# First attention of a two-layer transformer stack: the rows of a batch loaded by two transfers or by four

## The diff under test

The first attention uses the load routine of the second. Each batch's `k_rows` slot and `q_rows` slot come by one transfer of 16 heads each (288 KB), not by two of 8 heads. The load waits for all four quarters of the shifted scores of the slot's former batch, and the scores wait once, for the whole batch.

```diff
-def load_half(sp, c, b, r, half):
-    heads, rows_in = slice(half * H // 2, (half + 1) * H // 2), c["rows_in"][half]
-    rows, queries = c["k_dram"][0, bass.ds(b, 1)], c["q_dram"][0, bass.ds(b, 1)]
-    first, many = half * H // 2 * P, H // 2 * P
-    sp.dma_start(c["k_rows"][0:PRODUCTS, r, heads].rearrange("p h t -> p (h t)"),
-                 bass.AP(tensor=rows.tensor, offset=rows.offset + first,
-                         ap=[[H * P, PARTS * DK], [DK * H * P, PARTS], [1, many]])).then_inc(rows_in[r], 16)
-    sp.dma_start(c["q_rows"][0:PRODUCTS, r, heads].rearrange("p h t -> p (h t)"),
-                 bass.AP(tensor=queries.tensor, offset=queries.offset + first,
-                         ap=[[H * P, PARTS * DK], [0, PARTS], [1, many]])).then_inc(rows_in[r], 16)
...
             for b in range(AHEAD):
-                for half in range(2):
-                    load_half(sp, c, b, b, half)
+                load_rows(sp, c, 0, b, b)
...
             def load(b):
-                r = b % SLOTS
-                if layer == 0:
-                    for half in range(2):
-                        wait(sp, shifted, (b - SLOTS) * NQ + (half + 1) * NQ // 2)
-                        load_half(sp, c, b, r, half)
-                else:
-                    wait(sp, shifted, (b - SLOTS + 1) * NQ)
-                    load_rows(sp, c, layer, b, r)
+                wait(sp, shifted, (b - SLOTS + 1) * NQ)
+                load_rows(sp, c, layer, b, b % SLOTS)
...
-                if layer == 0 and q % 2 == 0:
-                    wait(pe, c["rows_in"][q // 2][r], of_slot(b, 16 * n_loads))
-                if layer == 1 and q == 0:
-                    wait(pe, rows_in[r], of_slot(b, 16 * n_loads) + 16 * 2 * batches_of_slot(r))
+                if q == 0:
+                    wait(pe, rows_in[r], of_slot(b, 16 * n_loads))
```

## What the kernel has to compute

```python
x = x + _L0_xattn_ref(_layernorm(x), ctx, ctx, ...)     # here the change acts
x = x + _L0_ffn_ref(_layernorm(x), ...)                 # 8 experts, top 2
x = x + _L1_xattn_ref(_layernorm(x), ctx, ctx, ...)     # the same shapes, causal
x = x + _L1_ffn_ref(_layernorm(x), ...)                 # quantised feed-forward

# _L0_xattn_ref
q, k, v = (split_heads(z @ W.T + b) for ...)            # (16, 16 heads, 128, 8)
scores = einsum('bhqd,bhkd->bhqk', q, k) / sqrt(8)
probs = softmax(scores)
out = einsum('bhqk,bhkd->bhqd', probs, v)
return merge_heads(out) @ Wo.T + bo
```

## Where the time went without the edit

| | before |
|---|---|
| median of 3 executions | 407.09 us (404.39 to 407.43) |
| the profiled execution's own time | 402.55 us |
| its span | 400.8 us |
| PE busy | 339.3 us (85%) |
| DVE busy | 265.6 us (66%) |
| ACT busy | 218.4 us (54%) |
| POOL busy | 124.4 us (31%) |
| issues of half a batch, `k_rows` and `q_rows` | 32 + 32, 144.0 KB each |
| mean granted clock of TensorE | 0.943 |

### Its profile

How to read it: one execution, slowest core, us unless ns; L and a number is a source line. 1 busy time by engine, 2 the same in 40 slices (tenths; PEclk the granted TensorE clock), 3 DMA queues, 4 the chain that set the end, 5 groups by cost and what they waited for, 6 DMA issues and landing times.

```text
span 400.8 us, 9568 instructions
## 1 busy us (share of the span) xinstructions
PE 339.3 (85%) x3349; PEld 246.2 (61%) x3354; DVE 265.6 (66%) x729; ACT 218.4 (54%) x440; POOL 124.4 (31%) x195
## 2 busy tenths in 40 slices
PE   2585779999969999999999999868999999755754
PEld 0353658887743677767677776645777777523533
DVE  6676665989736644662534535476778999379894
ACT  2234346787846655444334343324666677767784
POOL 8525051153641111011010010113665656414232
PEclk9968598999998999999999999998999999987897
DMA  6648864445172003720161100023365430000111
GB/s 186 163 130 211 207 168 137 160 140 152 30 208 83 2 0 65 153 47 2 39 197 40 26 13 0 0 44 108 90 182 138 128 125 11 4 1 0 28 34 46
DMA packets 54103, 35.05 MB, mean 87 GB/s; under 512 B 38744, under 2 KB 46256, under 8 KB 54064
## 3 DMA queue, kind: packets, MB, share of 16 engines
q1 hardware_dynamic: 44032, 31.43, 28.8%
q10 hardware_dynamic: 10032, 3.10, 3.3%
HBM read 24.60 MB, written 9.44 MB: 85 GB/s over the span
## 4 chain that ended last, share of the span: by engine, by line
PE 58%; DVE 19%; DMA 6%; SPq 6%; ACT 5%; issue 4%; ACTq 1%; DVEq 0%
PE ps_h L1548 14%; PE ps_ym L1558 14%; DVE negs L1104 6%; PE ps_vn L1006 5%; PE ps_e L989 4%; PE ps_s L971 4%; DMA x_all<-in_x 3%; PE ps_s L967 2%; PE ps_oy L1044 2%; DMA q_rows<-q_dram 2%; SPq L136 2%; SPq L133 2%; DVE in_xh L393 1%; PE ps_oy L1034 1%; DVE gu L1811 1%
## 5 line engine op out<-in xcount | busy, mean ns | idle before, releaser
L1104 DVE TENSOR_REDUCE negs<-ps_s 128x8 f32<-128x1024 f32 x64 | 77.9, 1219 | 14.5 <-PE ps_s L971 13.9
L1177 ACT ACTIVATE probs<-ps_e 128x512 f32<-128x512 f32 x128 | 69.6, 595 | 19.5 <-PE ps_e L989 18.4
L1461 DVE SCALAR_TENSOR_TENSOR x_all<-ps_ym,c_g,x_all 128x128 f32 (+1 forms) x128 | 36.0, 344 | 63.2 <-PE ps_ym L1558 63.0
L1558 PEld LDWEIGHTS ps_ym<-w,hid 128*128 128x128 f32 x512 | 60.8, 192 | 9.2 <-issue 6.7
L1674 ACT ACTIVATE hid<-ps_h,b 128x512 f32<-128x512 f32 x64 | 43.2, 684 | 35.7 <-PE ps_h L1548 34.3
L1548 PE MATMUL ps_h<-tok_t,w 128*128 (+1 forms) x128 | 62.1, 608 | 0.3 <-ACT tok_t L1659 0.3
L1558 PE MATMUL ps_ym<-w,hid 128*128 128x128 f32 x512 | 62.2, 276 | 0.0
L971 PE MATMUL ps_s<-k_rows,q_rows 96*128 96x128 bf16 x512 | 47.5, 229 | 3.8 <-DVE rest L716 1.9
L989 PE MATMUL ps_e<-q_rows,k_rows 128*128 128x128 bf16 x512 | 44.5, 226 | 2.9 <-DMA q_rows<-neg_t 2.7
L971 PEld LDWEIGHTS ps_s<-k_rows,q_rows 96*128 96x128 bf16 x512 | 37.7, 103 | 13.4 <-issue 4.4
L989 PEld LDWEIGHTS ps_e<-q_rows,k_rows 128*128 128x128 bf16 x512 | 35.8, 102 | 7.7 <-DMA q_rows<-neg_t 3.0
(11 more groups left out here) (215 smaller groups left out, 545.0 us busy)
## 6 DMA issues: line engine op xcount, KB each, us to landing
k_rows<-k_dram SPq DMA_DIRECT2D x32, 144.0 KB
q_rows<-q_dram SPq DMA_DIRECT2D x32, 144.0 KB
k_rows<-k_dram SPq DMA_DIRECT2D x16, 288.0 KB
q_rows<-q_dram SPq DMA_DIRECT2D x16, 288.0 KB
k_dram<-parts SPq DMA_DIRECT2D x35, 128.0 KB, 2.7
w<-in_w SPq DMA_DIRECT2D x16, 128.0 KB, 2.7
q_dram<-parts SPq DMA_DIRECT2D x15, 128.0 KB, 2.2
q_dram<-parts ACTq DMA_DIRECT2D x9, 128.0 KB, 2.5
```

Source lines behind the costliest of these rows:

```text
L1104: dve.tensor_reduce(negs[:, b % 2, pair * PAIR:(pair + 1) * PAIR], ps_s[pair][:].rearrange("p n (h k) -> p (n h) k", h=HQ), AX_X, ALU.max, ...
L1177: act.activation(probs[:, s, q, :], ps_e[:, q % 2, :], ACT.Exp, scale=SCALE).then_inc(exp_done, 1)
L1461: dve.scalar_tensor_tensor(out=batch_of(x_all, g * G + j), in0=ps_y[:, e % 2, j * D:(j + 1) * D], scalar=c_g[:, j, e:e + 1], in1=batch_of( ...
L1558: last = pe.matmul(ps_y[:, e % 2, j * D:(j + 1) * D], hid[:, (e % 2) * M + m, j * P:(j + 1) * P], w2[:, e, m, :], start=(m == 0), stop=(m ...
```

## A guess before measuring

The prediction took SyncE's queue in the first attention as the bound, 4.12 us a batch against TensorE's 3.81. Gains of 3 us at the start and 2 us in steady steps gave 407.1 - 5 = 402.1 us, range 397.5 to 407.5 us.

## Measured

Run time went down by 1.2%.

| | before | after |
|---|---|---|
| median, same chip | 404.75 us (402.91 to 407.43, 6 runs) | 401.26 us (398.9 to 405.95, 6 runs) |
| ratio | | 0.9882, 95% interval 0.9835 to 0.993 |
| the profiled execution's own time | 402.55 us | 400.22 us |
| its span | 400.8 us | 398.5 us |
| issues of `k_rows` and `q_rows` in the first attention | 64 of 144 KB | 32 of 288 KB |

The change makes the kernel 1.2% faster. The ratio leaves out executions over 1.5% above the fastest of the same kernel; two of the six of after are such ones, and therefore the medians, which keep all, stand only 0.9% apart.

What follows compares the result with a forecast made beforehand.

Steps and rivals of the forecast that it cites:

- the two terms of the sum: First attention: 3 us saved at the start and 2 us over nine steady steps, together 5 us.
- the queue is at its limit: First attention: SyncE's queue costs 4.12 us a batch, TensorE alone 3.81 us; the change takes about 1.6 us away.
- The start would give 3 us: Start of first attention: TensorE's waits of 1.05 and 1.65 us for laid maxima go, with some low-clock time; 3 us.
- The nine steady steps: First attention, later steps: TensorE sets the pace, at most 9 x 0.31 = 2.8 us gained, counted as 2.
- lag of 0.31 us a step: First attention, steady steps: the gain per step expected once TensorE, at 3.81 us, sets the pace instead of the queue.
- what is given up: First attention: each first half's early start; a whole load needs about 7.4 us, two steps are 7.6, a thin margin.
- the good microsecond later: First attention: 288 KB lands later than the half, steps take 4.4 us, kernel about 410.5; slower by over 1%: 0.14.
- the rest stays as it is: The other three blocks: nothing changes there, so they add nothing to the 5 us.

## Review

### Why the prediction was right

The prediction was 5 us less for the kernel, 407.1 - 5 = 402.1 us. Measured were 401.26 us after and a ratio of 0.9882 (0.9835 to 0.993), which is 4.8 us of 404.75; the medians lie 3.5 us apart. The size is right and so is the cause, but one of the two terms of the sum was reasoned wrongly, and that the absolute time fits within a microsecond is helped by luck: the kernel before turned out 2.3 us quicker than the 407.1 us that the prediction started from, and 5 us less than 404.75 would be 399.75 us.

The main cause of the gain is the time that SyncE's queue needs to issue transfers. Before, a batch of the first attention cost five issues of about 0.8 us each, 4.04 us when they follow each other without a gap, and TensorE moved at 4.05 us a step. So the queue had no time to spare, and what stores cost it at the start of the stage it could not make up: the layings of the maxima of batches 2 and 3 were issued 4.2 and 4.8 us after the maxima were ready, and TensorE waited. Whole loads cost three issues, 2.4 us, and the same layings were 1.6 us late and on time. The number that shows the cause: with two tiny transfers (32 bytes a row) added behind the whole loads of each batch the kernel is back at a ratio of 1.0007 (0.9974 to 1.004), while the same kernel without them has 0.9901 (0.9874 to 0.9929); in both, an addition of the output bias by GpSimd, which held VectorE up in some profiles, was cut into eight pieces.

- **That the queue is at its limit and that layings of maxima come late.** Right. In the profiled pair, TensorE's two waits of 1.05 and 1.65 us for laid maxima went, and the three steps from the turn of batch 2 to that of batch 5 took 14.10 us and not 17.71.
- **The start would give 3 us: both waits, and with them some time at a low clock.** Right, 3.6 us in the profiled pair. The two waits are 2.7 us of it. The clock is 1.4 us: just after the wait of 1.65 us, which left TensorE idle, its granted clock fell from 1.00 to 0.50, and the products up to the next turn took 4.28 us, against 2.86 us for the same products at 1.00 after the change. The first of the three steps was 0.6 us longer than before, which takes some back. The clock's part is not there in every execution: with half loads and the bias in pieces TensorE waited 1.21 and 1.33 us in the same places, and from 55 to 70 us the granted clock stayed at 1.00. Whole loads for the first six batches alone timed at 0.9914 (0.987 to 0.9959), 3.5 us of 404.55.
- **The nine steady steps would give 2 us.** Only the timed runs support it. Whole loads for the last ten batches alone timed at 0.9962 (0.9927 to 0.9997), 1.5 us. But the eight steps from turn 6 to turn 14 took 32.40 us before and 32.45 us after in the profiled pair, and after I had read that I expected no gain at all from this part. What was wrong is TensorE's pace in the sum: 3.81 us is its quickest step, not the mean. With the queue relieved the steps still took 4.06 us in the mean, since four of the eight take 4.26 to 4.29 us and end with a wait of 0.28 us for maxima that VectorE finishes late. The five issues of the kernel before take 4.04 us a batch where they follow each other without a gap. So there was no lag of 0.31 us a step to win, but a queue without slack, in which any lateness stays. How much of that is seen differs from execution to execution: with the bias in pieces the eight steps took 34.12 us with half loads, four of them with waits for laid maxima of 0.20 to 0.83 us, and 33.37 us with whole ones. That this is where the timed 1.5 us come from is my reading.
- **That nothing else is limited by what is given up.** Mostly right. A whole `q_rows` landed 4.59 us after its issue began, half of one after 4.40 us, so the whole load did not land the good microsecond later that would have made the kernel slower. Once, with the bias in pieces, TensorE waited 2.4 us for the rows of batch 4; in no other step of the changed kernel, with the bias in pieces or not, did it wait over 0.21 us for rows from 44 us on.
- **That the rest stays as it is.** Right for the work, but a single pair of profiles hides it. The lead was 5.04 us when the second attention began, 1.17 us of it from before the first scores and not shown to come from the change. It was 2.3 us at the end, since the start of the second attention took 22.69 us at a granted clock of 0.77, against 19.97 us at 0.91. In eight other kernels this stretch took 19.78 to 22.69 us without any tie to the loads.

Two things were tried against this account. Larger rows (4 KB for 2 KB) are not the reason, since with the two tiny transfers they are there and the gain is not, and the share of the DMA engines for a GB/s is the same (0.0033 and 0.0034). The Trainium skill's page "DMA: Bandwidth & Descriptors", section "Rules for kernel authors", says to coalesce many small transfers because under 64 KB one pays mostly overhead; the halves here had 144 KB, and what the runs show is a cost of the issuing queue. The same section notes that spreading transfers over issuing engines adds no bandwidth and only saves the sequencer's issue time; no run here moved the loads to another queue. Nor do two late layings seem to be the whole of it: with only those put forward, half loads kept and the bias in pieces, the kernel timed at 0.9962 (0.9932 to 0.9992), a gain of 0.4% against 1.0%, though the two intervals nearly touch. What stays open is how the gain divides between layings and rows that come late, since each follows from the same queue.

### What to carry to other kernels

Add up the issues of a queue for one step of the loop (number of transfers times the time of one issue) and hold the sum against the mean step of the bottleneck engine, over several steps and not the quickest one, even if the DMA engines are half idle. If the two are close, the queue cannot make up what it loses to stores or late starts: merge transfers first. Here an issue cost 0.76 to 0.81 us, with few exceptions, for 144 KB, 288 KB and 2.2 KB alike. Small transfers on which an engine waits, here 12 KB of maxima, suffer most, because they stand behind the large ones; and putting two of them forward helped there (15.02 against 16.08 us) and was lost again over the stage (69.70 against 69.33 us).

### What the runs showed of the hardware that was not expected

A VectorE operation on 128 x 16 numbers with two operands in SBUF, one of those that split the row maxima into their parts, takes 0.17 us elsewhere; it took 4.36 us when it started 0.2 us behind a GpSimd addition of 4.53 us (128 x 2048, SBUF in and out), and ended when that did. It happened in three of the ten profiles (whole loads for the first six batches, whole loads for the last ten, two layings forward), out of six with the bias added in one piece. A few tenths of a microsecond decide it: in the profile of the changed kernel that operation had ended at 51.41 us and the addition began at 52.11 us; the first operation of the next batch's split then took 0.75 us in place of 0.17, at the tail of the addition. VectorE's reductions to the maxima (line 1081), which read PSUM, took 1.205 to 1.226 us in all 64 cases of that profile, also beside it. The Trainium skill, "SBUF — State Buffer", section "Who interferes with whom", says that a VectorE instruction with two SBUF inputs contends with a GpSimd instruction that reads SBUF, that the order of issue decides which of two contending instructions blocks, and that reductions never contend on this chip. By that rule the held operation and the free reductions are what one should see, and the traces agree. With the addition cut into eight pieces of 0.73 us no such hold of over 1 us is seen in four profiles; in one an operation of the split that started 0.11 us behind a piece took 0.65 us and ended with it. The cut changed the time of the kernel before by nothing that can be measured (0.9997); how often that kernel is held at all is not known, since its one profile shows no long hold.

The granted clock at the start of the first attention also differs from execution to execution. From 45 to 50 us it was 0.50, the lower of the two levels (1.2 of 2.4 GHz), in the profiles before and after, and 0.93 in the changed kernel with the bias in pieces. TensorE was busy 9.06, 9.86 and 8.79 us of the 15 us before that in these three, so the work does not tell them apart in any way that I can see.
